# Keys over norms moved, chunk statistics and root apart, layer norm in three parts, five Gelu parts in one activation

## Chip, cores and metric

The kernel runs on 8 cores of one Trainium2 chip, one program on each. The metric is the device time in microseconds of the slowest core; lower is better. The engines are PE (TensorE), DVE (VectorE), ACT (ScalarE), POOL (GpSimd) and SP, whose queue only issues transfers here. Each runs its own list of instructions in order and waits on semaphores for the others.

## What is computed

4096 tokens of 256 features go through a layer norm, and then through two branches whose results are added to the input: a full attention with 16 heads of 16, and a two-layer transformer with attention in windows of 128 tokens and a gated feed-forward part.

```python
xn = layernorm(x)                                  # (1, 4096, 256)
out = x + attention(xn) + ffn(xn)
# attention: 16 heads of 16, softmax over all 4096 keys, gated weights and bias
def layer(x):                                      # twice, 8 heads of 64
    q, k, v = split(shift_token(x) @ wqkv)
    q, k = rotary_xpos(l2norm(q) * qs, l2norm(k) * ksc)
    x = x + local_attention(q, k, v) @ wo          # own window and the one before
    h = layernorm(shift_token(x)) * lg + lb
    a, g = split(h @ w1 + b1)
    return x + (a * gelu(g)) @ w2 + b2
```

## The kernel before

Each core owns 512 queries and needs the keys and values of all 4096 tokens. The program is one list of steps per engine, written out by hand; the order of the `wait_ge` calls and of the instructions is the order of execution.

**Chunks.** The tokens come in 8 chunks of 512 (`for c in range(NC)`). For a chunk DVE takes statistics and a reciprocal root in eight dependent steps (`normalised`, L1355, with `rsqrt`, L1327), for chunk c + 2 in iteration c. ACT scales that chunk (`chunk_scaled`, L1105), PE transposes it (L713), ACT copies it, and PE multiplies it into two halves of keys (`split_product`, L998) and into values (L1005). Each half is split into three bf16 parts: ACT takes the first part, DVE the rest (`split_rest`, L1378), ACT the second part, DVE the third (`split_last`, L1383); SP stores them (L510). The loop of DVE at L1604 has the order: rest and last of the first half, `normalised(c + 2)`, rest of the second half, last of the second half.

**Local steps.** The transformer's branch is cut into seven tiles of two windows (`TILES`), each a row of numbered steps r with four quarters; z counts from the end of the attention units. `places` spreads the steps over the last five chunks and over 160 slots (5 phases of 32). Tile 0 and the first steps of tile 1 lie in the chunks (0 in chunks 2 to 4, 1 in chunks 4 to 7), tile 1 goes on in phase 0, tile 2 in phases 0 and 1, tile 3 in 1 and 2, tile 5 in 2 and 3, tile 6 in 3 and 4. `take` runs the steps of a place, and every engine has a `local(t, r, quarter)` of its own.

**Queries and keys of a tile.** POOL multiplies a window's queries and keys by the rotation tables (L639, four products of swapped halves, L645, two of the straight ones). DVE adds the two (`rotated`, L1463, steps 4 and 7), computes the inverse norms of both windows together (`norms`, step 5) and multiplies the queries (L1479); POOL multiplies the keys (L654, here "keys over norms"). PE transposes window 0 in step 8 and window 1 in step 9 (`qk_transposed`, L846), once queries and keys of that window are through.

**The rest of a tile.** Layer norm lies in z = 1: statistics, aggregate, variance and the root in `normed_stats` (quarter 1), the scaling in `normed` (quarter 2); PE transposes it in z = 2. ACT takes the Gelu of six parts (five of 128 rows, one of 42) in z = 6 between two pairs of exponentials; this needs a table load before and after (L1204, L1205). DVE multiplies the gated parts (L1533) in z = 7.

**Slots.** In phase 0 the maxima of the first head group's scores are found (PE L740, DVE L1398). In phases 1 to 4 each slot has four scores (PE L764), four exponentials (ACT L1124) and the values' products (PE L776) for a head group, and in phases 1 to 3 two or three maxima for the next group beside them. DVE takes them between the quarters of the local steps, and inside a root after its steps 2, 4 and 6 (`between`). Three maxima are taken early, one at each place of chunk 7.

Of the kernel before, what the change touches and what calls it, by code (L numbers as in the profile page):

```python
# [26 lines left out]
P = 128  # L27
# [10 lines left out]
NC = N // CQ  # L38
# [90 lines left out]
def win(t, i):  # L129
    return WIN0[t] + windows(t).index(i)  # L130
# [141 lines left out]
def build(nc, a, out):  # L272
    ctx = ExitStack()
    with ctx:
# [298 lines left out]
        def _(pool):  # L573
# [43 lines left out]
            for t in range(NT):  # L617
# [7 lines left out]
                pool.wait_ge(g_tab, t + 1)  # L625

                for i in wins:
                    if len(wins) == 2 and i == 1:
                        pool.wait_ge(v_rn, 2 * t + 2)
                    pool.wait_ge(a_qk, win(t, i) + 1)  # L630
# [17 lines left out]

                pool.wait_ge(v_rn, 2 * t + 2)
                for i in wins:  # L650
                    pool.wait_ge(v_add, win(t, i) + 1)
                    k3 = qkr[:, i, INNER:2 * INNER].rearrange("p (h d) -> p h d", d=LD)
                    by = rn[:, (i * 2 + 1) * LH:(i + 1) * 2 * LH].unsqueeze(2).to_broadcast([P, LH, LD])
                    g.tensor_tensor(k3, k3, by, ALU.mult).then_inc(g_qkr, 1)  # L654
                if t + 1 < NT:
# [443 lines left out]
        def _(act):  # L1099
# [100 lines left out]
            def gelu(t):  # L1200
                for m in range(MT):
                    k = P if m < MT - 1 else MLAST
                    act.wait_ge(a_gb, FFN0[t] * MT + m + 1)
                    nc.scalar.activation(g_sb[0:k, m, first_fed(t):], g_sb[0:k, m, first_fed(t):], ACT.Gelu).then_inc(a_g, 1)  # L1204
                nc.scalar.activation(table_load[:], ident[:, 0:1], ACT.Exp)  # L1205
# [108 lines left out]
        def _(dve):  # L1314
# [38 lines left out]

            def normalised(c):
                dve.wait_ge(d_x[c % 2], (c // 2 + 1) * 16)  # L1355
                for w in range(QW):
                    ins = v.bn_stats(stats[:, w, 0, :], xc[:, c % 2, w, :])
                ins.then_inc(v_link, 1)
                dve.wait_ge(v_link, c * 3 + 1)
                for w in range(QW):  # L1360
                    ins = v.bn_aggr(mv[:, w, :], stats[:, w, 0, :])
                ins.then_inc(v_link, 1)
                dve.wait_ge(v_link, c * 3 + 2)
                v.tensor_scalar(var[:], mv[:, :, 1], LN_EPS, RSQRT_SCALE, ALU.add, ALU.mult).then_inc(v_link, 1)
                dve.wait_ge(v_link, c * 3 + 3)
                after(dve, a_xn, c - 3)
                rsqrt(x_rstd[:, c % 2], var[:], newton[:, 0:4])
                if c < 2:
                    dst = x_state[:, BACK:NWIN, :] if c else xn[:, 0]
                    for w in range(QW):  # L1370
                        ins = v.tensor_scalar(dst[:, w, :], xc[:, c, w, :], mv[:, w, 0:1], x_rstd[:, c, w:w + 1], ALU.subtract, ALU.mult)
                    ins.then_inc(v_xn, 1)
                else:
                    v.scalar_tensor_tensor(x_shift[:, c % 2], mv[:, :, 0], -1.0, x_rstd[:, c % 2], ALU.mult, ALU.mult).then_inc(v_norm, 1)
# [9 lines left out]

            normalised(0)
            dve.wait_ge(d_wraw, 32)
            v.scalar_tensor_tensor(wT, w_mask, 0.0, wT, ALU.is_gt, ALU.mult).then_inc(v_gate, 1)
            normalised(1)
            dve.wait_ge(d_bias, 64)
# [112 lines left out]

            def normed_stats(t, between):
                f = FFN0[t]
# [5 lines left out]
                ins.then_inc(v_st, 1)  # L1510
                between(0)
                dve.wait_ge(v_st, f + 1)
# [4 lines left out]
                v.tensor_scalar(var[:, 0:2], mv[:, 0:2, 1], LN_EPS, RSQRT_SCALE, ALU.add, ALU.mult).then_inc(v_rs, 1)  # L1517
                dve.wait_ge(v_rs, f + 1)
                rsqrt(rstd[:, 0:2], var[:, 0:2], newton[:, 0:2], between)
# [8 lines left out]
            def gated(t, m):  # L1528
                k = P if m < MT - 1 else MLAST
                dve.wait_ge(a_g, FFN0[t] * MT + m + 1)  # L1530
                dve.wait_ge(a_a, FFN0[t] * MT + m + 1)
# [30 lines left out]
            def local(t, r, quarter, between=lambda step: None):  # L1562
                k, z = r - UNITS_AT, r - after_units(t)
                if quarter == 1:
# [10 lines left out]
                    if fed(t) and z == 1:  # L1575
                        normed_stats(t, between)
                if quarter in (0, 1) and fed(t) and z == 7:
                    for m in range(MT // 2 * quarter, MT // 2 * (quarter + 1)):
                        gated(t, m)
                if quarter == 2:  # L1580
                    if fed(t) and z == 1:
                        normed(t)
                    if fed(t) and z == 8:
                        fed_forward(t)
                if quarter == 3:
                    if r == 5:
                        norms(t, between)
                    if r == 7:
                        rotated(t, 1)
# [16 lines left out]
            for c in range(NC):  # L1606
                first, second, third = (steps_in_chunk(c, place) for place in range(PLACES))
                split_rest(split_of[c, False, 0])
                take(first, [0, 1])
                split_last(split_of[c, False, 0])  # L1610
                if c + 2 < NC:
                    normalised(c + 2)
                take(first, [2, 3])
                early_maxima(c, 0)
                take(second, [0, 1])
                split_rest(split_of[c, False, 1])
                early_maxima(c, 1)
                take(second, [2, 3])
# [136 lines left out]
```

## Time and profile before

| | us |
|---|---|
| runs shown | 873.02, 868.62, 868.93 (median 868.93) |
| profiled execution | 872.15 |
| its span on the slowest core, core 2 | 870.3 (all cores: 856.6 to 870.3) |
| PE busy, share of the span | 746.8, 86% |
| DVE busy | 509.0, 58% |
| ACT busy | 480.5, 55% |
| POOL busy | 155.6, 18% |

A group of rows in the page names the line, the engine and the operation, then what it writes and reads, the count, the busy time and the mean duration, and the idle time before it with what ended most of it. A timeline lists instructions of an engine in order of time: start, duration, engine, line, operation, form and count, and in brackets the idle time of the engine just before and the instruction that ended it; rows without a bracket follow on without a gap worth listing. The chain of waits goes back from the last instruction to what released it, and lists start, duration and what ran. The granted clock is the share of full speed that TensorE's throttle gave it.

### The profile page before, as it was taken

How to read it: one execution, taken by the hardware profiler on the slowest of the kernel's cores; microseconds unless marked ns; L12 is line 12 of the kernel's file. 1: busy time of each engine (PE TensorE's matmuls, PEld its weight loads, DVE VectorE, ACT ScalarE, POOL GpSimd, SP SyncE). 2: the span in 40 equal slices, each digit the busy share in tenths (PEclk: the TensorE clock that was granted, in tenths of full speed). 3: DMA queues.
4: the chain of work that ended last, by engine and by line, in shares of the span. 5: the costliest groups of instructions: out<-in, count | busy, mean ns of one | idle time of the engine just before them, and what ended most of it. 6: DMA issues, size and time to landing. Idle time of an engine off the chain costs nothing.

```text
span 870.3 us, 10982 instructions; the slowest of 8 cores (856.6 to 870.3 us)
## 1 busy us (share of the span) xinstructions
PE 746.8 (86%) x3882; PEld 314.9 (36%) x3882; DVE 509.0 (58%) x846; ACT 480.5 (55%) x1006; POOL 155.6 (18%) x172
## 2 busy tenths in 40 slices
PE   3797969786879888999879888889997989899988
PEld 2454635432444321334423223222333432333434
DVE  6674567769864658875454776656777553421201
ACT  1554633131444545776563555576764564889682
POOL 2112253023220024111002121241120002411000
PEclk9998987797798999999999999999999998999999
DMA  8686577400330110536524030662312010430000
GB/s 197 183 228 178 159 192 141 78 1 8 53 62 1 28 21 5 135 47 100 104 64 81 1 61 1 85 117 48 49 22 29 12 26 12 87 49 2 1 0 25
DMA packets 37085, 58.60 MB, mean 67 GB/s; under 512 B 6375, under 2 KB 25191, under 8 KB 35747
## 3 DMA queue, kind: packets, MB, share of 16 engines
q1 hardware_dynamic: 31798, 43.87, 26.0%
q0 software_dynamic: 2064, 10.88, 4.4%
q10 hardware_dynamic: 3168, 3.15, 1.4%
q8 instruction: 31, 0.51, 0.3%
q14 instruction: 24, 0.20, 0.1%
HBM read 46.03 MB, written 11.80 MB: 66 GB/s over the span
## 4 chain that ended last, share of the span: by engine, by line
PE 61%; DVE 18%; ACT 10%; issue 6%; DMA 2%; SPq 2%; POOL 1%; ACTq 0%; DVEq 0%; POOLq 0%
PE ps L776 12%; PE ps L764 10%; DVE maxima L1398 10%; PE ps L740 7%; PE ps L930 7%; PE ps L828 6%; ACT arena L1124 4%; PE ps L943 3%; PE ps L865 2%; PE ps L898 2%; PE ps L889 2%; PE ps L877 2%; DMA k_stage<-in_x 2%; PE ps L998 1%; PE ps L861 1%
## 5 line engine op out<-in xcount | busy, mean ns | idle before, releaser
L1398 DVE TENSOR_REDUCE maxima<-ps 128x2 f32<-128x1024 f32 x256 | 310.4, 1222 | 155.5 <-PE ps L740 154.7
L1124 ACT ACTIVATE arena<-ps 128x512 f32<-128x512 f32 x512 | 276.3, 599 | 166.6 <-PE ps L764 165.0
L764 PE MATMUL ps<-q_stage,k_stage 99*128 99x512 bf16 x512 | 162.1, 393 | 23.5 <-ACT arena L1124 13.7
L776 PE MATMUL ps<-arena,v_stage 128*32 128x512 f32 x1024 | 141.5, 626 | 0.0
L740 PE MATMUL ps<-k_max,q_max 64*128 64x512 bf16 x512 | 105.2, 410 | 42.0 <-DVE maxima L1398 31.6
L764 PEld LDWEIGHTS ps<-q_stage,k_stage 99*128 99x128 bf16 x512 | 35.6, 97 | 176.5 <-ACT arena L1124 93.9
L639 POOL TENSOR_TENSOR arena<-arena,tab 128x256 f32<-128x256 f32 x48 | 35.1, 760 | 320.7 <-issue 185.3
L828 PE MATMUL ps<-wqkv,xT 128*128 128x512 f32 x148 | 77.2, 648 | 6.7 <-issue 2.0
L740 PEld LDWEIGHTS ps<-k_max,q_max 64*128 64x128 bf16 x512 | 24.8, 94 | 137.6 <-DVE maxima L1398 82.5
L678 POOL TENSOR_TENSOR e_sb<-e_sb,rsum 128x512 f32<-128x512 f32 x38 | 39.4, 1038 | 170.9 <-DVE rsum L1490 170.9
L930 PE MATMUL ps<-e_sb,w 128*128 128x256 f32 (+3 forms) x240 | 61.4, 400 | 2.0 <-ACT e_sb L1180 2.0
L930 PEld LDWEIGHTS ps<-e_sb,w 128*128 128x128 f32 (+1 forms) x240 | 43.0, 196 | 18.3 <-issue 6.8
L998 PE MATMUL ps<-arena 128*128 128x512 f32 x72 | 38.0, 654 | 5.5 <-DVE k_stage L1378 3.9
L1157 ACT ACTIVATE e_sb<-ps,nmax 128x256 f32<-128x256 f32 x76 | 35.4, 477 | 10.7 <-DVE nmax L1484 10.3
L828 PEld LDWEIGHTS ps<-wqkv,xT 128*128 128x128 f32 x148 | 28.0, 200 | 34.1 <-issue 33.0
L1100 ACT ACTIVATE arena<-ps 128x1024 f32<-128x1024 f32 (+1 forms) x29 | 25.3, 879 | 20.9 <-PE ps L713 15.0
L1484 DVE TENSOR_REDUCE nmax<-ps 128x2 f32<-128x512 f32 x38 | 26.0, 684 | 14.4 <-PE ps L865 14.4
L776 PEld LDWEIGHTS ps<-arena,v_stage 128*32 128x32 f32 x1024 | 20.4, 109 | 38.0 <-issue 26.2
L1005 PE MATMUL ps<-arena 128*128 128x256 f32 x128 | 31.3, 388 | 2.9 <-ACT v_in L1100 2.8
L943 PE MATMUL ps<-w,arena 128*128 128x256 f32 (+3 forms) x120 | 31.7, 395 | 0.0
L645 POOL TENSOR_TENSOR arena<-arena,tab 128x512 f32<-128x512 f32 x24 | 30.9, 1307 | 1.0 <-PE ps L943 1.0
L1005 PEld LDWEIGHTS ps<-arena 128*128 128x128 f32 x128 | 24.4, 194 | 15.0 <-ACT v_in L1100 5.8
(148 smaller groups left out, 730.5 us busy)
## 6 DMA issues: line engine op xcount, KB each, us to landing
k_stage<-k_parts SPq DMA_DIRECT2D x96, 128.0 KB, 5.3
k_parts<-k_stage SPq DMA_DIRECT2D x16, 384.0 KB, 4.8
k_max<-k_parts SPq DMA_DIRECT2D x48, 128.0 KB, 5.8
v_in<-v_tiles SPq DMA_DIRECT2D x16, 256.0 KB, 6.0
k_stage<-in_x ACTq DMA_DIRECT2D x6, 512.0 KB, 6.4
wqkv<-in_wqkv POOLq DMA_DIRECT2D x2, 1536.0 KB, 11.5
w<-in_w POOLq DMA_DIRECT2D x2, 1364.0 KB, 10.1
v_tiles<-v_in SPq DMA_DIRECT2D x4, 512.0 KB, 6.1
```

The source lines that it names most:

```text
L678: g.tensor_tensor(e_sb[:, u % 2], e_sb[:, u % 2], rsum[:, u % 2].unsqueeze(2).to_broadcast([P, 2, ST]), ALU.mult).then_inc(g_en, 1)
L740: ins = mm(ps[:, bank + rg, :], q_max[r, hg % 2, hp, w * P:w * P + P], k_max[r, hp, ch * CQ:ch * CQ + CQ], start=True, stop=True)
L764: mm(ps[:, score_bank(hg, jt, h), :], k_stage[0:KALL, k % RING, h, at:at + P], q_stage[0:KALL, hg % 2, h, :], start=True, stop=True).then_ ...
L776: ins = mm(ps[VE * h:VE * h + VE, ACC, :], v_stage[:, k % 2, jt % KQT, VE * h:VE * h + VE], probs[:, e % PROBS, :], start=(jt == 0), stop= ...
L828: ins = mm(ps[:, F0 + b, :], (xT0, xT1)[kk][:, i * P:i * P + P], wqkv[:, kk, b * INNER:(b + 1) * INNER], start=(kk == 0), stop=(kk == 1))
L930: ins = mm(ps[0:k, F0 + (2 * p + j) % 3, (m % 2) * ST + lo:(m % 2) * ST + ST], w1[:, kk, at:at + k], hT[:, kk, lo:], start=(kk == 0), stop ...
L943: ins = mm(ps[lo:P, F2, w * D:w * D + D], uT[0:k, m, w * P + lo:w * P + P], w2[0:k, m, :], start=(m == 0), stop=(m == MT - 1))
L998: ins = mm(ps[:, split_bank(s), :], wT[:, kk, at:at + P], xnT[:, c % 2, kk, :], start=(kk == 0), stop=(kk == 1))
L1005: ins = mm(ps[:, V_BANK, (w % 2) * D:(w % 2) * D + D], xnT[:, c % 2, kk, w * P:w * P + P], wT[:, kk, 2 * D:3 * D], start=(kk == 0), stop=( ...
L1124: nc.scalar.activation(probs[:, e % PROBS, :], ps[:, score_bank(hg, jt, h), :], ACT.Exp).then_inc(a_exp, 1)
L1157: ins = nc.scalar.activation(e_sb[:, u % 2, j, :], ps[:, F0 + j, 0:ST], ACT.Exp, bias=nmax[:, u % 2, j:j + 1], accum_out=esum[:, u % 2, j: ...
L1398: v.tensor_reduce(maxima[:].rearrange("p (r x) c -> p r x c", r=2)[:, :, hp * QW + w, ch:ch + 1], ps[:, bank:bank + 2, :], AX.X, ALU.max). ...
```

## The change

Four edits, none of which changes a result. POOL takes keys over norms of window 0 ahead of the rotation of window 1 (both stand behind the wait for the norms). The statistics of chunk c + 2 (with the variance) and its root become two functions; the first goes behind the last two quarters of the first place's local steps, the second behind the rest of the second half. In layer norm the statistics stay in quarter 1, the root goes to quarter 2 and the scaling to quarter 3. The five full Gelu parts become one activation, which waits for all six gates at once; the gated product of a part waits for the activation that has it.

```diff
+                def keys_over_norms(i):
+                    pool.wait_ge(v_rn, 2 * t + 2)
+                    pool.wait_ge(v_add, win(t, i) + 1)
+                    k3 = qkr[:, i, INNER:2 * INNER].rearrange("p (h d) -> p h d", d=LD)
+                    by = rn[:, (i * 2 + 1) * LH:(i + 1) * 2 * LH].unsqueeze(2).to_broadcast([P, LH, LD])
+                    g.tensor_tensor(k3, k3, by, ALU.mult).then_inc(g_qkr, 1)
+
                 for i in wins:
                     if len(wins) == 2 and i == 1:
-                        pool.wait_ge(v_rn, 2 * t + 2)
+                        keys_over_norms(0)
                     pool.wait_ge(a_qk, win(t, i) + 1)
...
-                pool.wait_ge(v_rn, 2 * t + 2)
-                for i in wins:
-                    pool.wait_ge(v_add, win(t, i) + 1)
-                    k3 = qkr[:, i, INNER:2 * INNER].rearrange("p (h d) -> p h d", d=LD)
-                    by = rn[:, (i * 2 + 1) * LH:(i + 1) * 2 * LH].unsqueeze(2).to_broadcast([P, LH, LD])
-                    g.tensor_tensor(k3, k3, by, ALU.mult).then_inc(g_qkr, 1)
+                keys_over_norms(wins[-1])
...
             def gelu(t):
-                for m in range(MT):
-                    k = P if m < MT - 1 else MLAST
-                    act.wait_ge(a_gb, FFN0[t] * MT + m + 1)
-                    nc.scalar.activation(g_sb[0:k, m, first_fed(t):], g_sb[0:k, m, first_fed(t):], ACT.Gelu).then_inc(a_g, 1)
+                lo = first_fed(t)
+                act.wait_ge(a_gb, FFN0[t] * MT + MT)
+                nc.scalar.activation(g_sb[:, 0:MT - 1, lo:], g_sb[:, 0:MT - 1, lo:], ACT.Gelu).then_inc(a_g, 1)
+                nc.scalar.activation(g_sb[0:MLAST, MT - 1, lo:], g_sb[0:MLAST, MT - 1, lo:], ACT.Gelu).then_inc(a_g, 1)
...
-            def normalised(c):
+            def normalised_stats(c):
                 dve.wait_ge(d_x[c % 2], (c // 2 + 1) * 16)
...
                 v.tensor_scalar(var[:], mv[:, :, 1], LN_EPS, RSQRT_SCALE, ALU.add, ALU.mult).then_inc(v_link, 1)
+
+            def normalised_root(c):
                 dve.wait_ge(v_link, c * 3 + 3)
                 after(dve, a_xn, c - 3)
                 rsqrt(x_rstd[:, c % 2], var[:], newton[:, 0:4])
...
-            def normed_stats(t, between):
+            def normed_stats(t):
...
-                between(0)
...
                 v.tensor_scalar(var[:, 0:2], mv[:, 0:2, 1], LN_EPS, RSQRT_SCALE, ALU.add, ALU.mult).then_inc(v_rs, 1)
-                dve.wait_ge(v_rs, f + 1)
+
+            def normed_root(t, between):
+                dve.wait_ge(v_rs, FFN0[t] + 1)
                 rsqrt(rstd[:, 0:2], var[:, 0:2], newton[:, 0:2], between)
...
             def gated(t, m):
-                dve.wait_ge(a_g, FFN0[t] * MT + m + 1)
+                dve.wait_ge(a_g, FFN0[t] * 2 + (2 if m == MT - 1 else 1))
...
                 if quarter == 2:
                     if fed(t) and z == 1:
-                        normed(t)
+                        normed_root(t, between)
...
                 if quarter == 3:
                     if r == 5:
                         norms(t, between)
+                    if fed(t) and z == 1:
+                        normed(t)
...
                 split_last(split_of[c, False, 0])
+                take(first, [2, 3])
                 if c + 2 < NC:
-                    normalised(c + 2)
-                take(first, [2, 3])
+                    normalised_stats(c + 2)
                 early_maxima(c, 0)
                 take(second, [0, 1])
                 split_rest(split_of[c, False, 1])
+                if c + 2 < NC:
+                    normalised_root(c + 2)
                 early_maxima(c, 1)
```

## Rows read from the trace of the kernel before

**Rows 1.** The page: shares of the chain that ended last.

```profile
PE 61%; DVE 18%; ACT 10%; issue 6%; DMA 2%; SPq 2%; POOL 1%; ACTq 0%; DVEq 0%; POOLq 0%
```

**Rows 2.** The chain in order of time, chunks 1 and 4: start us, us, what.

```profile
35.86 1.33 DVE stats L1357 x4
...
39.57 0.61 DVE k_stage L1378
...
41.32 1.96 ACT q_stage L1108 x4
...
71.87 1.32 DVE stats L1357 x4
```

**Rows 3.** Timeline of PE, chunks 1 to 4 and the start of tile 1.

```profile
44.62 1.96 PE L998 MATMUL ps<-arena 128*128 128x512 f32 x4 [2.42 <-DVE k_stage L1378]
...
55.36 1.99 PE L1005 MATMUL ps<-arena 128*128 128x256 f32 x8 [0.80 <-ACT v_in L1100]
...
77.42 0.68 PE L846 MATMUL ps<-mats,arena 128*128 128x128 f32 x4 [3.75 <-POOL arena L654]
...
80.51 3.75 PE L828 MATMUL ps<-wqkv,xT 128*128 128x512 f32 x4 [1.56 <-ACT kT L1100]
```

**Rows 4.** Timeline of PE, tile 1 in chunk 7.

```profile
116.93 1.94 PE L846 MATMUL ps<-mats,arena 128*128 128x128 f32 x8 [4.48 <-issue]
118.66 3.62 PE L998 MATMUL ps<-arena 128*128 128x512 f32 x4
...
124.39 1.04 PE L846 MATMUL ps<-mats,arena 128*128 128x128 f32 x8
```

**Rows 5.** Timeline of POOL, tile 1: second rotation, keys of window 0.

```profile
109.31 3.63 POOL L639 TENSOR_TENSOR arena<-arena,tab 128x256 f32<-128x256 f32 x4 [10.91 <-DVE rn L1350]
...
115.79 1.03 POOL L654 TENSOR_TENSOR arena<-arena,rn 128x512 f32<-128x512 f32 x1
```

**Rows 6.** Timeline of all engines, tile 2's Gelu and PE behind it.

```profile
291.75 1.95 ACT L1204 ACTIVATE arena<-arena 128x256 f32<-128x256 f32 x6
...
296.24 0.39 PE L740 MATMUL ps<-k_max,q_max 64*128 64x512 bf16 x2 [1.49 <-ACT arena L1124]
```

**Rows 7.** Timeline of DVE, chunk 1's first root step and chunk 4's rotated sum.

```profile
37.82 0.17 DVE L1343 TENSOR_SCALAR x_rstd<-var 128x4 int32<-128x4 int32 x1
...
75.50 0.68 DVE L1463 TENSOR_TENSOR arena<-arena 128x512 f32<-128x512 f32 x1
```

**Rows 8.** The line that issues the chunk loads (L1115): its time to landing.

```profile
DMA to landing us min/median/max: 4.6/6.4/8.3
```

**Rows 9.** Timeline of DVE, tile 1: rotated sums of windows 0 and 1.

```profile
100.48 1.21 DVE L1463 TENSOR_TENSOR arena<-arena 128x1024 f32<-128x1024 f32 x1
...
115.86 2.05 DVE L1463 TENSOR_TENSOR arena<-arena 128x1024 f32<-128x1024 f32 x1 [2.37 <-POOL arena L645]
```

**Rows 10.** Timeline of all engines, tile 2: keys of window 0, rotated sum.

```profile
212.32 1.04 POOL L654 TENSOR_TENSOR arena<-arena,rn 128x512 f32<-128x512 f32 x1
212.39 2.05 DVE L1463 TENSOR_TENSOR arena<-arena 128x1024 f32<-128x1024 f32 x1
```

**Rows 11.** Timeline of all engines, tile 5: second rotation's end, rotated sum.

```profile
577.91 2.51 POOL L645 TENSOR_TENSOR arena<-arena,tab 128x512 f32<-128x512 f32 x2
...
581.89 1.21 DVE L1463 TENSOR_TENSOR arena<-arena 128x1024 f32<-128x1024 f32 x1
```

**Rows 12.** Timeline of all engines, tile 6: rotated sum, first transposition.

```profile
752.83 2.05 DVE L1463 TENSOR_TENSOR arena<-arena 128x1024 f32<-128x1024 f32 x1 [4.46 <-POOL arena L645]
753.89 1.06 PE L846 MATMUL ps<-mats,arena 128*128 128x128 f32 x8 [0.56 <-POOL arena L654]
```

**Rows 13.** Timeline of ACT: a copy of 1024 columns.

```profile
60.43 1.02 ACT L1100 ACTIVATE arena<-ps 128x1024 f32<-128x1024 f32 x1 [0.81 <-PE ps L713]
```

**Rows 14.** Spans and mean granted clock of two cores.

```profile
core 0: 858.8 us, clock 0.958
...
core 2: 870.3 us, clock 0.943
```

More of the change, by code:

```diff
@@ L1383, in split_last @@
                 v.tensor_tensor(parts[:, s % SPARE, 2, :], rest[:, s % 2], parts[:, s % SPARE, 1, :], ALU.subtract).then_inc(v_p3, 1)
-            normalised(0)
+            normalised_stats(0)
+            normalised_root(0)
             dve.wait_ge(d_wraw, 32)
             v.scalar_tensor_tensor(wT, w_mask, 0.0, wT, ALU.is_gt, ALU.mult).then_inc(v_gate, 1)
-            normalised(1)
+            normalised_stats(1)
+            normalised_root(1)
             dve.wait_ge(d_bias, 64)
@@ L1575, in local @@
                     if fed(t) and z == 1:
-                        normed_stats(t, between)
+                        normed_stats(t)
                 if quarter in (0, 1) and fed(t) and z == 7:
```

## Prediction

> **What bounds the kernel now.** I read the engine shares of the chain that ended last first, then that chain in order of time, then the timelines of the engines that it names, stretch by stretch. Over the whole span the chain lies on PE for 61%, on DVE for 18%, on ACT for 10% [rows 1], so PE is the bound on average, and an edit to the other three pays only in stretches where they stop PE. There are three kinds of such stretches.
>
> First the chunk stage, up to 80.5 us. Seen along chunk 1, the chain does not touch PE: DVE takes the statistics, the whole root and only then the next split; ACT goes on with second part, values and the scaled chunk; then the two alternate up to the next chunk's last split [rows 2]. PE meanwhile waits for DVE (2.42 us at 44.62), for POOL (3.75 us at 77.42) and for ACT (1.56 us at 80.51) [rows 3]. From 80.51 to 112.45 us PE runs without a stop, and what DVE and ACT do there is covered.
>
> Second, tile 1 in chunk 7: PE stands still for 4.48 us until POOL has finished keys over norms of window 0, which stand behind the rotation of window 1 [rows 4, 5]. Third, the Gelu of tiles 2, 3, 5 and 6: ACT has two table loads and six activations between two pairs of exponentials, and PE waits for the exponentials (1.49 us in tile 2) [rows 6].
>
> **Statistics and root apart (chunks 0 to 5).** In chunk 1 the statistics begin at 35.86, the root at 37.82, and the split behind it at 39.57; ACT starts the scaled chunk at 41.32 [rows 2, 7]. So the halves cost 1.96 and 1.75 us, and the scaled chunk starts 5.46 us after the statistics. Afterwards the split runs from +1.96 to +2.57 (0.61), ACT's second part and values (1.14, from 40.18 to 41.32) end at +3.71, and the root runs beside them from +2.57 to +4.32. The root ends last, so the scaled chunk starts at +4.34: 1.12 us saved per chunk (1.75 would be, if the root ended before the values). Chunks 0, 1 and 2 have this pattern: 3.4 us.
>
> In chunk 3 POOL's first rotation stretches the root, and the values need PE, which between 44.62 and the stop at 77.42 stands still only once, for 0.80 us [rows 3]; I take 1.0 us there, between 0 and 1.4. In chunk 4 the statistics start at 71.87 and the rotated sum of tile 0, which the old order put behind the root, at 75.50 [rows 2, 7]. The new order has it ahead of the statistics, so POOL's keys and PE's transposition, behind the stop of 3.75 us, come over 3 us earlier, and PE has that done before ACT is ready. But the path to PE's start at 80.51 is statistics, split, scaled chunk, keys copied: it keeps the sum and gains 1.12 us again. Together 3.4 + 1.0 + 1.1 = 5.5; I take 5.2, less 0.3 for the root's contention with POOL. Bounds: 2.3 (two of chunks 0 to 2, if PE holds the rest) to 6.
>
> Queued behind the moved steps: the second half's last split stands behind the root, but the root itself ends earlier than the split's old turn. In chunk 5 the root waits for a split whose product PE delivers late, and the scaled chunk comes 0.7 us later; PE runs without a stop there and transposes it much later, so this costs nothing. The input transfers land within 8.3 us [rows 8], and issue and use stay over 9 us apart. The queue of SP, which from chunk 4's stores on issues the loads for the maxima without a pause, moves forward with those stores.
>
> **Keys over norms of window 0 ahead of the second rotation.** About 1.05 us of POOL work goes ahead of 6.5 us. In tile 1 the rotation starts at 109.31 and the keys at 115.79 [rows 5]; the keys will be done at 110.4, and PE, free at 112.45, need not wait: 4.48 us. But the second rotation ends 1.05 us later, at 116.9, and DVE stands at the rotated sum for it, with the first maximum, the queries over norms and a split queued behind. The sum takes 2.05 us now, because keys run beside it, and 1.21 us alone, as for window 0 [rows 9]; so it ends at 118.1 and the first maximum at 119.3, where it ended at 119.0. PE has transposition and product done at about 115.2 (0.97 and 1.72 at full clock) and must wait for that maximum before the second one: a new stop of 4.1 us takes the place of the old one. Values and window 1's transposition, at 124.39 now [rows 4], follow at 121.5 if PE keeps the full clock, 2.9 us earlier, and near 124 if it falls to half as it did behind the old stop, where four matmuls took 3.62 us for 1.88 elsewhere [rows 4]. I take 1.2 us, between the two and nearer to the row; bounds 0 and 2.9.
>
> In tile 2 DVE comes to the sum just as POOL begins the keys [rows 10]; it will wait 1.05 us and run 0.84 us less: -0.2 us. In tiles 3, 4 and 5 DVE comes later than POOL, by 1.5 us in the nearest, tile 5 [rows 11], and PE does not wait: 0. In tile 6 PE waits 0.56 us for the keys of window 0, which goes; DVE's wait of 4.46 us grows by a microsecond, but its sum gets as much shorter [rows 12]: +0.4 us.
>
> The Trainium skill (GPSIMD Engine Reference, Specifications) says that POOL shares its SBUF interfaces with VectorE and that they contend where a VectorE instruction has two SBUF inputs. By that the sum shortens and the maxima, which read PSUM, are untouched, as I have it; without it tile 1 would lose 0.8 us.
>
> **Gelu.** Six activations take 1.95 us [rows 6], each some 0.40 and overlapping by 0.09. A copy of 1024 columns takes 1.02 us [rows 13], so a column costs (1.02 - 0.40) / 768 = 0.8 ns and 1280 columns 1.2 to 1.3 us; with the sixth part 1.54 to 1.65. Saved are 0.3 to 0.4 us per tile, and as PE waits for ACT in four of the five: 4 x 0.37 = 1.5 us, bounds 1.2 and 1.6. DVE's gated products, which now wait for five parts together, are called for a slot later, when all are done; in tile 6 DVE waits, but PE takes them later still.
>
> **Layer norm in three parts.** Its instructions stay. In tiles 1, 2, 3 and 6 the order on DVE comes out the same, as maxima are missing or fall at the same root step; in tile 5 the second maximum goes from behind two root steps to ahead of them, and the next one, for which PE waits, keeps its place behind root, norm and copy. 0, within 0.3 either way.
>
> **Sum.** 5.2 + 1.2 - 0.2 + 0.4 + 1.5 = 8.1 us. The profiled execution took 872.15 us, with a span of 870.3; 8.1 less is 864.0. It stood 3.2 us above the median of the runs, 868.93, so the forecast is 860.8. With every term at its low end (2.3 + 0 - 0.2 + 0 + 1.2, layer norm -0.3) the gain is 3.0 and the time 865.9; at the high ends (6 + 2.9 + 0.4 + 1.6 + 0.3) it is 11.2 and 857.7.
>
> **The rivals.** The clock comes on top. Core 0 spans 858.8 us at a mean granted clock of 0.958, core 2 870.3 at 0.943 [rows 14]: with two levels, some 27 us more at half for 11.5 us, 0.42 us each. The time is that of the slowest core, so where the stretches at half fall moves it by several microseconds.
>
> (a) PE or transfers hold the chunk stage: the split gives only its low end, and tile 1 nothing. For it: PE has hardly a gap in chunk 3. Against it: its stops up to 80.5 us are larger than what I take. 860.8 + 2.9 + 1.2 = 864.9; 0.15.
>
> (b) With the stop of 4.48 us gone or moved, phase 0 begins at full clock on all cores, as on core 0: half of core 2's excess, 6 us, is spared: 855; 0.10.
>
> (c) Slower: PE stays at half through phase 0 on the slowest core. The stops of 3.75 and 1.56 us merge into one of 4 us, and one of 4.1 us remains in chunk 7, right ahead of phase 0. From 19 us more at half (8.1 / 0.42) the gain is gone; with as much again as core 2 has over core 0, 27 us, it ends at 860.8 + 11.5 = 872.3. Against it: all cores have the fall at both places already. 0.04. The Trainium skill (TensorE: Matmul & The Clock Gate, Why this matters for your kernels) warns of idle gaps between bursts of matmuls, for which the clock falls; here they shrink on the whole, and by the rule the time is the one given.
>
> (d) As (c), with 12 to 17 us more at half: 866 to 868; 0.08. That the change does not do what it says (the long activation as slow as five) costs 1.5 us and lies inside the range.
>
> **The numbers.** The forecast, 857 to 864, has 0.63. Measurements of this kernel tell about 0.5%, 4.3 us, from no change, so faster means below 864.6: the forecast, (b) and half of (a), 0.80. The other half of (a) and most of (d) are the same, 0.15; (c) and a little of (d) are slower, 0.05. The range, 853 to 866.5, takes in the forecast, (b), (a) and the low ends of all terms.
>
> **What would show it.** Right: chunk 1's scaled chunk starts 4.3 us after its statistics; PE's first projection of tile 1 starts near 75.3 us; PE no longer stops ahead of tile 1's first transposition but ahead of the second early maximum; two Gelu activations take some 1.6 us. Wrong: the scaled chunk waits for values and not for the root; PE stands at 75 us for a product or a transfer; the stretches at half clock in phase 0 are longer than before.

## The result, and the profile after

The changed kernel needs 859.74 us (median of 5 executions, 857.88 to 864.09), the kernel before 868.98; the ratio is 0.9879, 95% interval 0.9835 to 0.9923. The forecast was 860.8. The number was met, but not as the sum had it: as the runs below show, about half of the gain is the work that the sum counts, and the other half is an effect that it left to a rival with a chance of 0.10, and that came by another way than the rival had it. To see this one has to look at cores, not at the time alone.

The core list of the changed kernel's profiled execution (864.09 us, span 862.3 on core 4); [rows 14] answer to it.

```profile
core 0: 857.0 us, clock 0.952
...
core 2: 853.1 us, clock 0.960
...
core 4: 862.3 us, clock 0.932
core 5: 861.9 us, clock 0.934
core 6: 850.9 us, clock 0.962
```

Timeline of PE on core 2: the stops of the chunk stage, of tile 1 and behind tile 2's Gelu. It answers to [rows 3, 4, 6].

```profile
41.96 1.95 PE L1000 MATMUL ps<-arena 128*128 128x512 f32 x4 [2.98 <-DVE k_stage L1382]
...
75.82 3.75 PE L830 MATMUL ps<-wqkv,xT 128*128 128x512 f32 x4 [4.58 <-ACT kT L1102]
...
108.50 1.09 PE L848 MATMUL ps<-mats,arena 128*128 128x128 f32 x8 [0.27 <-DVE arena L1485]
...
115.07 0.56 PE L742 MATMUL ps<-k_max,q_max 64*128 64x512 bf16 x2 [3.76 <-DVE maxima L1404]
115.56 3.46 PE L1007 MATMUL ps<-arena 128*128 128x256 f32 x8
118.86 1.04 PE L848 MATMUL ps<-mats,arena 128*128 128x128 f32 x8
...
285.90 0.39 PE L742 MATMUL ps<-k_max,q_max 64*128 64x512 bf16 x2 [1.12 <-ACT arena L1126]
```

The first projection of tile 1 starts at 75.82 us for 80.51, behind one stop of 4.58 us where there were two of 3.75 and 1.56. The stop of 4.48 us ahead of tile 1's first transposition is gone, and one of 3.76 us stands ahead of the second early maximum; behind it eight products take 3.46 us for 1.89 elsewhere, nearly as at half clock (1.2 GHz for 2.4). Two stops of chunks 1 and 2, 1.43 us (at 40.22) and 2.42 us, have become one of 2.98 us.

Timeline of DVE on core 2: chunk 1's statistics, split and first root step, and chunk 3's statistics and first root steps.

```profile
34.26 1.39 DVE L1359 BATCH_NORM_STATS2 stats<-k_stage 128x6 f32<-128x256 f32 x4
...
36.17 0.68 DVE L1382 SCALAR_TENSOR_TENSOR k_stage<-ps,k_stage 128x512 f32<-128x512 f32 x1
36.77 0.16 DVE L1345 TENSOR_SCALAR x_rstd<-var 128x4 int32<-128x4 int32 x1
...
55.96 1.40 DVE L1359 BATCH_NORM_STATS2 stats<-k_stage 128x6 f32<-128x256 f32 x4
...
59.41 0.64 DVE L1345 TENSOR_SCALAR x_rstd<-var 128x4 int32<-128x4 int32 x1
60.09 0.64 DVE L1346 SCALAR_TENSOR_TENSOR newton<-x_rstd 128x4 f32<-128x4 f32 x1
60.76 1.20 DVE L1347 TENSOR_TENSOR newton<-newton,var 128x4 f32<-128x4 f32 x1
```

Timeline of POOL on core 2, chunk 3 and chunk 7.

```profile
59.30 1.41 POOL L646 TENSOR_TENSOR arena<-arena,tab 128x256 f32<-128x256 f32 x2 [25.53 <-ACT arena L1102]
...
105.10 1.42 POOL L632 TENSOR_TENSOR arena<-arena,rn 128x512 f32<-128x512 f32 x1 [11.38 <-DVE rn L1352]
```

Timeline of ACT on core 2: the scaled chunk of chunks 1 and 3, and tile 2's Gelu. It answers to [rows 2, 6].

```profile
38.53 2.07 ACT L1110 ACTIVATE q_stage<-k_stage,x_shift,x_rstd 128x256 f32<-128x256 f32 x4 [0.53 <-DVE x_shift L1378]
...
63.17 2.07 ACT L1110 ACTIVATE q_stage<-k_stage,x_shift,x_rstd 128x256 f32<-128x256 f32 x4 [1.16 <-DVE x_shift L1378]
...
281.78 1.27 ACT L1205 ACTIVATE arena<-arena 128x1280 f32<-128x1280 f32 x1
282.96 0.40 ACT L1206 ACTIVATE arena<-arena 42x256 f32<-42x256 f32 x1
```

In chunk 1 the scaled chunk starts 38.53 - 34.26 = 4.27 us after its statistics (4.34 was forecast); in chunk 3 it is 63.17 - 55.96 = 7.21 us, where it was 66.73 - 59.78 = 6.95: there the root now starts with POOL's rotation, and its first three steps take 0.64, 0.64 and 1.20 us for 0.16; in the old order only the last two instructions lay beside it (0.59 and 0.65 us). Keys over norms of window 0 come right at the norms. The two Gelu activations take 281.78 to 283.36, 1.58 us for 1.95.

**Two kinds of cores.** Every execution gives the span and mean granted clock of each core. Over the 55 executions of the kernel before that the comparisons below use, 279 of 440 core spans have a clock of 0.95 or more and average 859.1 us; 161, more than one in three, lie below ("low cores" from here on) and average 865.1. Executions in which the cores of one die ran much longer than the others, at a low clock, are left out of all averages and counts. The time is that of the slowest core; nearly every execution has a low core (53 of 55), and in 51 of the 55 the slowest core is one. Where they part can be read in two windows of the kernel before (busy time of PE, PEld, which is its weight load, DVE, ACT and POOL, each with the count of instructions, then granted clock, DMA share, GB/s):

```profile
core 0 of [0, 1, 2, 3, 4, 5, 6, 7], span 858.8 us
...
130.00:135.00 5.00, 4.12 (x52) 2.56 (x52) 4.42 (x7) 2.66 (x11) 1.05 (x2) 1.00 0.69 139
...
core 2 of [0, 1, 2, 3, 4, 5, 6, 7], span 870.3 us
...
130.00:135.00 5.00, 5.00 (x21) 2.14 (x20) 4.00 (x5) 1.51 (x5) 1.87 (x2) 0.50 0.69 134
```

With the same work, core 2 runs tile 1's local scores at 1.2 GHz and core 0 at 2.4. The long stretch at half clock lasts 13.7 us there, and another of 10.2 us follows at 160. In the first five executions of the changed kernel 2 of 40 core spans are low, and the other 38 average 854.8. The two are cores 4 and 5 of the profiled execution, and they are low for another reason (see the other rivals).

### The profile page after: what moved, and what is told of

It is laid out like the page before. It is cut to its first block, busy times and chain, and to the rows that moved or that the text cites. A ratio compares the mean times of both kernels' runs of the same rounds, so it can differ in the third digit from the quotient of the medians.

```text
span 862.3 us, 10968 instructions; the slowest of 8 cores (850.9 to 862.3 us)
## 1 busy us (share of the span) xinstructions
PE 750.2 (87%) x3882; PEld 319.4 (37%) x3882; DVE 510.1 (59%) x846; ACT 480.1 (56%) x986; POOL 155.2 (18%) x172
## 4 chain that ended last, share of the span: by engine, by line
PE 62%; DVE 16%; ACT 9%; issue 7%; POOL 2%; DMA 2%; SPq 2%; ACTq 0%; DVEq 0%; POOLq 0%
PE ps L778 12%; PE ps L766 10%; DVE maxima L1404 9%; PE ps L742 7%; PE ps L932 7%; PE ps L830 6%; ACT arena L1126 4%; PE ps L945 4%; PE ps L867 3%; PE ps L891 2%; PE ps L900 2%; PE ps L879 2%; DMA k_stage<-in_x 1%; PE ps L863 1%; PE ps L1007 1%
## 5 line engine op out<-in xcount | busy, mean ns | idle before, releaser
L778 PE MATMUL ps<-arena,v_stage 128*32 128x512 f32 x1024 | 139.0, 616 | 0.0
L932 PEld LDWEIGHTS ps<-e_sb,w 128*128 128x128 f32 (+1 forms) x240 | 43.1, 197 | 18.2 <-issue 6.9
L632 POOL TENSOR_TENSOR arena<-arena,rn 128x512 f32<-128x512 f32 x13 | 14.0, 1075 | 127.3 <-DVE rn L1352 109.2
L1007 PE MATMUL ps<-arena 128*128 128x256 f32 x128 | 33.7, 411 | 0.2 <-ACT v_in L1102 0.2
```

Of the source, the lines that this page charges most:

```text
L778: ins = mm(ps[VE * h:VE * h + VE, ACC, :], v_stage[:, k % 2, jt % KQT, VE * h:VE * h + VE], probs[:, e % PROBS, :], start=(jt == 0), stop= ...
L932: ins = mm(ps[0:k, F0 + (2 * p + j) % 3, (m % 2) * ST + lo:(m % 2) * ST + ST], w1[:, kk, at:at + k], hT[:, kk, lo:], start=(kk == 0), stop ...
L1007: ins = mm(ps[:, V_BANK, (w % 2) * D:(w % 2) * D + D], xnT[:, c % 2, kk, w * P:w * P + P], wT[:, kk, 2 * D:3 * D], start=(kk == 0), stop=( ...
```

## The experiments

Theories: **the sum** (the parts save work and waits on the path, and the time falls by what they save), and **the clock** (a part of the gain is that low cores become rare). The first four runs are the kernel before with one part each.

**Statistics and root apart, alone.**

```diff
-                if c + 2 < NC:
-                    normalised(c + 2)
                 take(first, [2, 3])
+                if c + 2 < NC:
+                    normalised_stats(c + 2)
...
                 split_rest(split_of[c, False, 1])
+                if c + 2 < NC:
+                    normalised_root(c + 2)
```

> The kernel before with only the chunk statistics and the root taken apart. Theory of the sum: the gain is the one seen at PE's first projection of tile 1, which in the changed kernel starts at 75.82 us on core 2 (80.51 before, and the first transposition starts at nearly the same time in both); so that projection starts at 75.5 to 76.5 us, the stop of 4.5 us ahead of tile 1's first transposition stays, and the time is 4 to 5 us under the kernel before, at 864 to 865. Rival theory of the clock: the parts of the change pay mainly by where TensorE's stretches at half clock fall; then the projection still starts near 76 us, but the gain at the end has little to do with it: under 2 us, or over 7 us, with a visible difference in the half-clock stretches between 110 and 200 us.

Measured: 0.9917 (0.9886 to 0.9948), 861.6 us. Cores at 0.95 or more average 857.3, only 1.8 us less; low cores are 3 of 56. The projection starts 52.3 us after chunk 0's statistics, averaged over the cores, for 55.5. So the waits saved are worth a part, and the clock gives the rest: neither theory holds alone.

**Keys over norms first, alone.**

```diff
+                        keys_over_norms(0)
                     pool.wait_ge(a_qk, win(t, i) + 1)
...
-                for i in wins:
+                keys_over_norms(wins[-1])
```

> The kernel before with only the keys over norms of window 0 moved ahead of the second rotation. Theory of the sum: ahead of tile 1's first transposition PE no longer stops (4.48 us before), but it stops some 3.8 us ahead of the second early maximum, as in the changed kernel; the second transposition of tile 1 starts 0.5 to 1.5 us earlier than before (124.39 us on core 2), and the time is 1 us less, 867 to 869: no difference that can be measured. Rival theory of the clock: with the stop moved, the 13.7 us at half clock that four of the eight cores had around 130 us are gone, and the slowest core gains 4 to 6 us: 863 to 865.

Measured: 0.9953 (0.9929 to 0.9978), 865.6 us. Timeline of PE, core 2:

```profile
111.78 1.09 PE L848 MATMUL ps<-mats,arena 128*128 128x128 f32 x8 [0.26 <-DVE arena L1481]
...
118.35 0.61 PE L742 MATMUL ps<-k_max,q_max 64*128 64x512 bf16 x2 [3.76 <-DVE maxima L1400]
118.89 3.78 PE L1007 MATMUL ps<-arena 128*128 128x256 f32 x8
122.46 1.91 PE L848 MATMUL ps<-mats,arena 128*128 128x128 f32 x8
```

The stop has only moved, and half clock stands behind the new one as behind the old. Cores at 0.95 or more average 859.2: nothing gained. Low cores are 9 of 96, and that is the whole gain: the clock theory, as far as this part goes.

**The long Gelu activation, alone.**

```diff
-                for m in range(MT):
...
+                nc.scalar.activation(g_sb[:, 0:MT - 1, lo:], g_sb[:, 0:MT - 1, lo:], ACT.Gelu).then_inc(a_g, 1)
```

> The kernel before with only the five full Gelu parts in one activation. Theory of the sum: 1.59 us for the two activations, as in the changed kernel, for 1.95, so 0.36 us in each of four tiles, 1.4 us in all: 867.5. Rival: the earlier end of the Gelu is taken up, as PE has its own work or waits for DVE right behind: 0 to 0.5 us, and the distances between the tiles' layer norms and the end stay as they were.

Measured: 0.9981 (0.9954 to 1.0008), 866.7 us, 1.7 us less by the ratio. Low cores are 24 of 88, for 82 of 200 of the kernel before beside them; the others average 856.5, 2.6 us less, more than the sum has. The run below with 21 activations tells the size.

**Layer norm in three parts, alone.**

```diff
-                normed_stats(t, between)
+                normed_stats(t)
...
+                normed_root(t, between)
```

> The kernel before with only the layer norm in three parts. Theory of the sum: nothing but the order of two maxima against the root in tile 5 changes, 0 within 0.3 us: 868.9. Rival: the maximum that is no longer held behind the statistics, or the scaling that now ends later, moves PE's transposition of the layer norm by more than 0.5 us per tile, 1.5 us or more over five tiles, either way.

Measured: 0.9988 (0.9962 to 1.0015), 868.7 us; 859.3 on cores at 0.95 or more, low cores 32 of 96. No difference.

The next four ran beside each other, the changed kernel among them.

**The changed kernel again.** Edit: none.

> The changed kernel again, beside the next three on one chip. Theory of two shares: on cores whose mean granted clock is 0.95 or more (the kernel before: 859.0 us on average over 118 of 200 core spans) it spans about 4.5 us less, 854 to 855; and cores below 0.95 (82 of those 200, 865.3 us on average) become rare, under one in ten. Together the slowest core's time is 860 to 861. Rival, the sum of the parts alone: every core spans 8 us less, and the share of cores below 0.95 stays at four in ten.

Measured: 0.9913 (0.9890 to 0.9936), 859.8 us; 855.4 on average, none of 48 core spans low. Beside them the kernel before had 858.7 and 26 low of 88.

**Without the move of the keys.**

```diff
-                        keys_over_norms(0)
+                        pool.wait_ge(v_rn, 2 * t + 2)
```

> The changed kernel with the keys over norms of window 0 back behind the second rotation. If moving them is worth what their own run showed on undisturbed cores, nothing, then cores at 0.95 or more span 854 to 856 and, as the split statistics alone already made cores below 0.95 rare, the slowest core needs 859 to 862: the same as the changed kernel. If the move is worth its forecast of 1.2 us or more beside the other parts, both are 1 to 3 us above it.

Measured: 0.9919 (0.9896 to 0.9943), 860.4 us; 854.8 on cores at 0.95 or more, 2 of 40 low. Beside the split statistics the move is worth nothing: both make the same low cores rare, and that can be had only once. That would be why the single gains (0.83, 0.47, 0.19 and 0.12%) add up to 1.6% and the whole gives 0.9 to 1.2%; by their intervals the sum could lie as low as 1.1%, so the difference itself is likely and not shown.

**The first early maximum ahead of the rotated sum.**

```diff
+                if c + 1 == NC:
+                    early_maxima(c, 0)
                 take(first, [2, 3])
```

> The changed kernel, but in the last chunk DVE takes the first early maximum ahead of the rotated sum of window 1 and not behind it. The maximum's scores are there at 109.6 us on core 2, and DVE stands idle for 3.06 us before the sum, so it costs the sum nothing. If PE's stop of 3.76 us ahead of the second early maximum is on the path, it goes, the second transposition of tile 1 starts at 115.7 us instead of 118.86, and the time is 2.5 to 3 us less than the changed kernel's. If the path there runs through POOL and DVE (the rotated sum, its keys and queries), PE stops as long ahead of that transposition instead, and the gain is under 1 us.

Measured: 0.9909 (0.9879 to 0.9939), 859.9 us, the same as the changed kernel. But cores at 0.95 or more average 852.5, 2.9 us less: the stop was on the path. PE's timeline on core 1:

```profile
116.52 1.07 PE L848 MATMUL ps<-mats,arena 128*128 128x128 f32 x8 [2.04 <-DVE arena L1485]
```

Low cores come back, 5 of 40, and each execution but one has one or two. Windows of cores 1 and 6:

```profile
core 1 of [0, 1, 2, 3, 4, 5, 6, 7], span 850.7 us
...
120.00:125.00 5.00, 2.81 (x20) 1.14 (x16) 4.98 (x8) 2.39 (x9) 1.10 (x2) 1.00 0.94 296
...
core 6 of [0, 1, 2, 3, 4, 5, 6, 7], span 857.2 us
...
120.00:125.00 5.00, 4.29 (x18) 1.79 (x18) 4.38 (x7) 2.16 (x9) 1.49 (x2) 0.50 0.66 238
```

This is the mirror image of the keys' move: work saved, time of the slowest core unchanged.

**Three more orders.** The same, and one on ACT and one on DVE:

```diff
+                if c == 4:
+                    take(third, [0, 1])
                 if c + 2 < NC:
                     chunk_scaled(c + 2)
...
                 if c + 2 < NC:
                     normalised_root(c + 2)
+                if c == 3:
+                    take(first, [2, 3])
```

> The changed kernel with three more orders: the maximum ahead of the rotated sum as in the run before; in chunk 4 ACT copies tile 0's transposed keys ahead of the scaled chunk, so that PE's first projection of tile 1 waits for DVE's copies (74.55 us on core 2) and not for ACT (75.68); in chunk 3 the sum of squares of tile 0 stands behind the root. Worked out from the changed kernel's trace: 2.5 to 3 us, 1.2 us and 0.9 us, so PE's first projection starts 2 us earlier and the time is 4 to 5 us less than the changed kernel's. If the freed time is taken up by a longer stretch at half clock, or by DVE in the phase that follows, the projection starts earlier and the end does not.

Measured: 0.9906 (0.9878 to 0.9935), 859.3 us; 851.1 on cores at 0.95 or more, 4.3 us under the changed kernel, and 6 of 40 low. The stop ahead of the first projection falls to 3.4 us, and DVE's copies end it.

The last four ask what the stops and the Gelu are worth by themselves.

**The kernel before, its stop of 4.48 us filled.**

```diff
-                for rg in range(2):
...
+                for _ in range(11 if hg == 0 and i == 0 else 1):
+                    for rg in range(2):
```

> The kernel before, but PE computes the first early maximum's two products eleven times over, into the same place: ten times 0.39 us of PE work, which fill its stop of 4.48 us ahead of tile 1's first transposition and delay nobody, as DVE reads them 5 us later. If that stop is why four in ten cores go on at half clock for 13.7 us around 130 us, cores below 0.95 become as rare as in the two runs that moved something there (under one in ten), cores at 0.95 or more gain up to 2 us, since the product and the values behind the stop take 1.9 us and not 3.6, and the slowest core needs 863 to 865. If the stop has no part in it, the share stays at four in ten (two of eight at the least) and the time at 868.

Measured: 0.9970 (0.9952 to 0.9987), 865.7 us; 858.3 on cores at 0.95 or more, but 28 of 96 low (53 of 152 of the kernel before beside them). Timeline of PE on core 4:

```profile
109.74 2.55 PE L741 MATMUL ps<-k_max,q_max 64*128 64x512 bf16 x22
114.62 1.06 PE L847 MATMUL ps<-mats,arena 128*128 128x128 f32 x8 [2.33 <-issue]
115.52 1.88 PE L999 MATMUL ps<-arena 128*128 128x512 f32 x4
```

The 22 products take 2.55 us and not 4.3, so a stop of 2.33 us is left; still TensorE keeps its full clock behind it on every core (1.88 us for 3.62 in [rows 4]). Windows of the same run, cores 0 and 2, 10 us further on:

```profile
core 0 of [0, 1, 2, 3, 4, 5, 6, 7], span 861.9 us
...
130.00:135.00 5.00, 5.00 (x46) 3.12 (x46) 2.69 (x4) 1.78 (x6) 0.92 (x1) 0.50 0.52 142
...
core 2 of [0, 1, 2, 3, 4, 5, 6, 7], span 858.9 us
...
130.00:135.00 5.00, 4.71 (x60) 2.80 (x56) 4.42 (x7) 2.68 (x10) 1.09 (x2) 1.00 0.63 136
```

So the half clock right behind a stop and the long stretch in the local scores are two things: the first goes with the stop, the second does not.

**The Gelu in 21 activations**, on the changed kernel.

```diff
+                w = (ST - lo) // 4
+                for m in range(MT - 1):
+                    for j in range(lo, ST, w):
+                        ins = nc.scalar.activation(g_sb[:, m, j:j + w], g_sb[:, m, j:j + w], ACT.Gelu)
```

> The changed kernel, but the activation of five Gelu parts is cut into twenty of 64 columns (40 in tile 1), so that only the number of instructions grows. Each takes 0.15 to 0.2 us, so a tile's Gelu takes 3.3 to 4.3 us for 1.59, 2.2 us more. If PE waits for it in four tiles, as forecast, cores at 0.95 or more span 855.4 + 4 x 2.2 = 862 to 866 us. If the long activation paid by something else than its own duration, as the 2.6 us that it alone saved on such cores might say where 1.4 were expected, the distance is not in proportion: under 4 us, or over 12.

Measured: 1.0015 (0.9985 to 1.0045), 868.4 us; 862.3 on cores at 0.95 or more, 21 of 80 low. Timeline of ACT, then of PE behind it, core 1:

```profile
280.02 3.03 ACT L1208 ACTIVATE arena<-arena 128x64 f32<-128x64 f32 x20
...
285.90 0.39 PE L742 MATMUL ps<-k_max,q_max 64*128 64x512 bf16 x2 [2.88 <-ACT arena L1126]
```

In the changed kernel PE's stop at the same place is 1.12 us (on core 2 in the fence of PE above, and on core 1). 3.03 - 1.27 = 1.76 us more on ACT, 2.88 - 1.12 = 1.76 more on PE, and 862.3 - 855.4 = 6.9 on the core: 3.9 times 1.76. The stops say the same one by one: behind the Gelu of tiles 2, 3, 5 and 6 PE waits 1.49, 3.32, 1.49 and 3.64 us in the kernel before, 1.12, 2.95, 1.12 and 3.27 in the changed one (both core 2), and 2.88, 4.71, 2.88 and 5.03 here (core 1). So the four tiles of the forecast are confirmed, and with them 4 x 0.37 = 1.5 us for the change; the 2.6 us of the part alone had another cause besides, or its scatter. The low cores here are not those of the kernel before: in the profiled execution no core has the long stretch near 130 us.

**The changed kernel, its stop of 4.58 us filled.**

```diff
+                for _ in range(5 if t == 1 else 1):
                     for hf in range(2):
```

> The changed kernel, but PE repeats tile 1's transposition four more times, 2 us of work that lies in its stop of 4.58 us ahead of tile 1's first projection and delays nobody, as DVE reads the result 2.5 us later. If that stop is what brings TensorE to half clock at 75 to 78 us, on the stretch up to 108 us in which PE does not stop, the 6.8 us at half there become 3.4 or none and tile 1's first transposition in chunk 7 comes 1.7 to 3.4 us nearer to the first projection: 1.5 to 3 us on every core. If a stop of 2.5 us has the same effect, nothing changes: 855.4 on cores at 0.95 or more, 860 for the slowest.

Measured: 0.9888 (0.9862 to 0.9915), 858.5 us; 852.4 on cores at 0.95 or more, 3.0 us less, and 2 of 40 low. Timeline of PE on core 2:

```profile
71.99 2.35 PE L812 MATMUL ps<-mats,x_state 128*128 128x128 f32 x20
77.16 1.95 PE L831 MATMUL ps<-wqkv,xT 128*128 128x512 f32 x4 [2.82 <-ACT kT L1103]
```

A window of core 5 (columns as before):

```profile
76.00:84.00 8.00, 8.00 (x30) 4.80 (x29) 3.25 (x11) 2.98 (x5) 1.26 (x1) 1.00 0.99 275
```

Windows of the changed kernel: cores 5 and 6, to which we come back, and the same window as above on core 7.

```profile
core 5 of [0, 1, 2, 3, 4, 5, 6, 7], span 861.9 us
...
90.00:110.00 20.00, 20.00 (x54) 10.79 (x53) 12.08 (x25) 10.19 (x17) 5.79 (x7) 0.81 0.57 151
...
core 6 of [0, 1, 2, 3, 4, 5, 6, 7], span 850.9 us
...
90.00:110.00 20.00, 19.71 (x72) 11.55 (x70) 14.39 (x27) 11.90 (x20) 8.60 (x9) 1.00 0.62 176
...
core 7 of [0, 1, 2, 3, 4, 5, 6, 7], span 856.0 us
...
76.00:84.00 8.00, 7.94 (x17) 4.27 (x18) 0.69 (x1) 0.96 (x2) 2.40 (x3) 0.68 0.97 261
```

On core 2 the four projection products behind the stop take 1.95 us for 3.75; so they do on five of the eight cores, and on the other three, behind the same stop of 2.8 us, still 3.44 to 3.64. The granted clock from 76 to 84 us is 1.00 on core 5, for 0.68. PE does not stop again on core 2 before 107 us; there it now waits 2.88 us for the keys, but on the average of the eight cores tile 1's second transposition comes 40.9 us behind the first projection, for 43.1 in the changed kernel. The time of the slowest core, 858.5 us, is not clear of the changed kernel's 859.8.

**Three orders and the fill.** Edit: the last two together.

> The three more orders together with the repeated transposition, the stop there being 3.4 us without it and 1.4 us with it. The three orders alone gave 851.1 us on cores at 0.95 or more, but one core in seven was below 0.95 and the slowest core needed 858 to 859. If the fill spares 3.4 us at half clock: 849.5 on such cores. Whether the slowest core gains (856 or less) depends on the cores below 0.95, which this edit, 40 us ahead of the place where they part from the others, should leave at one in seven; then it stays at 857 to 859.

Measured: 0.9852 (0.9823 to 0.9881), 855.4 us: below both kernels, and its interval lies clear of the changed kernel's second one (0.9890 to 0.9936) and not of the first. Cores at 0.95 or more average 850.4, none of 32 is low. Timeline of PE, core 1:

```profile
73.47 1.95 PE L831 MATMUL ps<-wqkv,xT 128*128 128x512 f32 x4 [1.65 <-DVE xT L1462]
```

The expectation left low cores at one in seven; with 32 core spans, none of them low, that it erred is likely and not settled.

## Why the prediction was right, and where it was not

**Statistics and root apart: the mechanism right, the sum too high.** Chunks 0 to 2 save 1.1 us each as worked out. The step that failed first is "I take 1.0 us there, between 0 and 1.4" for chunk 3: the distance to the next statistics grew from 12.00 to 12.87 us, a loss of 0.9. The sum of squares went ahead of the split, the root behind both, into POOL's rotation (rows above), which cost 2.0 us, where 0.3 were taken off and the old order had lost 0.9; and the rotated sum moved in ahead of the next statistics. Chunk 4 gained the same 0.6 back and gave 1.74 for 1.1. On core 2 this leaves 4.3 us for 5.2. The Trainium skill (GPSIMD Engine Reference, Specifications), by which VectorE contends with POOL where its instruction has two SBUF inputs or runs in a 2-port mode, fits tile 1's second rotated sum (1.22 us where keys no longer run beside it, 2.05 in [rows 9]) and the root's second and third step. The first slowed step, 0.64 us, has a single input, and no run here shows its mode.

The second failure is a loss that the sum does not have: the merged stop of 2.98 us. In three profiled executions with the split (that part alone, the changed kernel twice) TensorE falls to half behind it on 17 of 24 cores, before on one of 8. Timeline of PE of the changed kernel, core 0, where the product takes 3.63 us for core 2's 1.95:

```profile
41.06 3.63 PE L1000 MATMUL ps<-arena 128*128 128x512 f32 x4 [2.98 <-DVE k_stage L1382]
```

There the gain at tile 1's projection is 2.0 to 2.9 us and not 4.3; the mean over cores is 3.0.

**Keys first: stops as forecast, size wrong.** The old stop goes and a new one of 3.76 us (4.1 forecast) comes; the second transposition follows the first projection 0.5 us (changed kernel) to 0.9 us (alone) closer than before, for 1.2. At the end nothing is left of it. Tile 2 went as worked out: the sum waits 1.24 us for POOL and takes 1.23 us for 2.05. In tile 6 PE's 0.56 us go, but 0.73 us for the queries come ahead of the second transposition: 0 for +0.4.

**What phase 0 took back.** From tile 1's layer norm on PE to tile 2's it is 97.4 to 98.3 us on the four cores of the kernel before at 0.95 or more; in the two profiled executions of the changed kernel it is 97.6 to 98.2 on four cores and 100.3 to 100.9 on ten (104.4 and 104.7 on cores 4 and 5, whose clock is another, see below), and on the ten the half clock between 150 and 175 us is longer (10.2 and 3.4 us for one stretch of 6.8). The four low cores of the kernel before take 100.2 to 100.9 us there as well: the ten cores keep this part of what made a core low and are rid of the 13.7 us near 130. No step of the forecast had these 2.6 us. So on cores at 0.95 or more the whole gain is 3.3 us (855.4 for 858.7 side by side) to 4.3, half of the 8.1.

**Gelu and layer norm: right**, 1.5 us (0.37 in each of the four stops) and no difference.

**The rival that came true.** Rival (b) said that the change spares the half clock with which phase 0 begins on the slower cores, and gave it 0.10. Low cores fell from 161 of 440 to 2 of 88, those two of another kind, and where nearly every execution had one, hardly any does: this is the other 4 to 5 us on the slowest core. Its mechanism, full clock because the stop of 4.48 us is gone, is not what happens: filling that stop left low cores at 28 of 96. Each of two parts makes them rare by itself, and the maximum's move brings them back. What they share is only that the work ahead of the local scores shifts by a few microseconds. Why one core goes to half there and another, with the same program, in the same execution, does not, stays open.

**The other rivals.** (a) fell with chunks 0 to 2: neither PE nor a transfer held them. (c) and (d) did not come. Cores 4 and 5 of the changed kernel's profiled execution look like (c), and are not: from 90 to 110 us core 5 has a granted clock of 0.81, core 6 of 1.00 (windows under the filled stop of 4.58 us), and 0.81 stands in each single window of 5 us from 85 to 150 us. That is no mixture of full and half clock, but a level between them. Timeline of PE on core 5, where four products take 2.28 us for 1.88 at full clock and over 3.4 at half:

```profile
85.82 2.28 PE L1000 MATMUL ps<-arena 128*128 128x512 f32 x4
```

By the clock record of the trace core 5 spends 135 us of its span at this level and 64 at half, core 6 none and 67, and core 5 spans 11.0 us more. What brings two cores to it, and not the others, no run here shows. The price that (c) took from [rows 14], 0.42 us per microsecond at half, is a little high for the changed kernel: between its cores 0 and 6, which have the two levels only, some 17 us more at half go with 6.1 us, about 0.36 each.

The Trainium skill (TensorE: Matmul & The Clock Gate, Why this matters for your kernels) warns of idle gaps between bursts. The runs agree for the half clock right behind a stop (the one of 4.58 us, filled, gave 3.0 us on the average core at 0.95 or more), and the forecast should have priced the two merged stops by it; it used the rule only for the total of the stops, which shrank.

## What to carry to other kernels

Where the time is that of the slowest of several cores, split each run's cores by their granted clock first, and read an edit's saving on the undisturbed ones and its effect on their number apart; the two need not go together. A mean clock does not tell time at half from time at a level between, so look at short windows before pricing it. Price merged and moved stops by the dense work behind them and not by their total; a stop that can't be removed may be filled with repeated matmuls that nobody waits for. When a step is moved to hide behind another engine, look who works in its new place: here a root of small instructions, of which only the last two had lain beside POOL's rotation, came to start with it.

## What the runs showed of the hardware

A stop of 1.43 us left the clock at full, and so did, on all eight cores, stops of 1.65 us (three orders and the fill) and of 2.33 us with repeated products ahead of them. Behind 2.42 us it fell on one core of the kernel before, behind 2.83 us with repeated transpositions ahead on three of eight, behind 2.98 us on 17 of 24, behind 4.58 us on all eight (the changed kernel's profiled execution). Two cores of one execution ran for 125 and 135 us at a granted clock of 0.81, in which four products took 2.28 us for 1.88. Small DVE instructions of 4 columns took 0.64 to 1.20 us for 0.16 beside POOL's rotation. Twenty activations of 64 columns took 0.15 us each, one of 1280 columns 1.27 us.
